# Decay origin, wait placement and layer-norm placement in the attention part of a fused FFN, gated linear attention, FFN layer

## The diff under test

It does three things. First, TensorE's waits for a block: those in front of each of the four families are taken out and one set stands in front of the whole block (`block_waits`); waits that a later one in the same engine's order covers are dropped (`v_hmid`, `v_st` and `v_hp1` for most pairs, and the evacuations of wq and wk), and the wait of `from_state` for `intra` rides on its first matmul. Second, the decays are counted from a chunk's first token: `scan`'s result goes straight into the two exponentials on ScalarE, the subtraction of the value at the chunk's middle (`ALU.subtract` on 128x512 F32, DVE), the small exponential `E1` (ScalarE) and the product `Fc` (DVE) are gone, and the state is scaled by `E2` itself. Third, x's layer norm for the next group moves: statistics and centring from the fifth and sixth head pair of a group to the second, scaling from the seventh to the third, where it stands ahead of `scale_q`; in the last group statistics and centring move from the third pair to the second and scaling from the fourth to the third. The load of x for the group after and its squares on ScalarE move with it, the squares to the last four pairs of a group.

```diff
@@ -36,23 +36,19 @@
 
     if i <= 17:
         return i
-    if i < F2:
-        return 2 * i - 17
     return 2 * i - 18 if i <= F2 + 1 else i + 16
 
 
 def ly(a):
-    return 18 + 2 * a if a < NG - 2 else 19 + 2 * a
+    return 19 + 2 * a
 
 
 def norm_at(N):
 
     a, j = N // NJ, N % NJ
-    if a == NG - 1:
-        return {2: ("x", F2), 3: ("y", a - 1)}.get(j)
     if j == 3 and a >= 1:
         return ("y", a - 1)
-    return ("x", A0 + a + 1) if j == 4 else None
+    return ("x", A0 + a + 1) if j == 1 else None
 
 
 def xa_slot(z):
...
@@ -423,17 +417,14 @@
             for z in range(4):
                 xaload(z)
             for a in range(NG):
+                xbload(A0 + a + 2)
                 if a >= 1:
                     for m in range(NJ):
                         z = NJ * (a - 1) + m
                         xastore(z)
                         if m >= 1:
                             xaload(z + 3)
-                        if m == (1 if a == NG - 1 else 5):
-                            xbload(A0 + a + 2)
                     xaload(NJ * a + 3)
-                else:
-                    xbload(A0 + a + 2)
             for z in range(NN - 4, NN):
                 xaload(z)
             for z in range(NN - NJ, NN):
@@ -623,22 +614,7 @@
                     n = mm(p[:, :], col(W[0]["wo"], k, m), yraw[a % 2][:, tile(k)], start=(k == 0), stop=(k == NJ - 1))
                 n.then_inc(t_o, 1)
 
-            def x_free(N):
-
-                if N >= 2:
-                    e.wait_ge(v_st, N - 1)
-                if N >= 3:
-                    e.wait_ge(v_hmid, N - 2)
-                    if (N - 3) // NJ < NG - 1:
-                        e.wait_ge(v_h, N - 2)
-
             def intra(N):
-
-                if N == 0:
-                    e.wait_ge(evF[5], FU1 // 6)
-                else:
-                    e.wait_ge(a_y, N)
-                e.wait_ge(v_st, N + 1)
                 j = N % NJ
                 for b in range(4):
                     for c in range(2):
@@ -651,12 +627,6 @@
                 i.then_inc(t_yi, 1)
 
             def scores(N):
-                for kind in ("Q", "K"):
-                    n = AU[kind, N]
-                    e.wait_ge(evA[n % 3], n // 3 + 1)
-                if N == 0:
-                    for b in (3, 4):
-                        e.wait_ge(evF[b], FU1 // 6)
                 qn, kn = q[N % 4], k_[N % 3]
                 for b in range(4):
                     for hh in range(2):
@@ -671,10 +641,6 @@
             def products(N, first):
 
                 a, j = N // NJ, N % NJ
-                if j % 4 == 0:
-                    n = AU["V", NJ * a + j + 3]
-                    e.wait_ge(evA[n % 3], n // 3 + 1)
-                e.wait_ge(s_kt[N % 3], 16 * (N // 3 + 1))
                 for b in range(4):
                     for c in range(2 if a < NG - 1 else 1):
                         for hh in range(2):
@@ -687,8 +653,6 @@
 
             def from_state(N):
 
-                e.wait_ge(t_yi, N + 1)
-                e.wait_ge(v_hp1, N + 1)
                 for b in range(4):
                     for c in range(2):
                         for hh in range(2):
@@ -697,12 +661,42 @@
                             r = slice(64 * hh, 64 * hh + 64)
                             i = mm(PY[c][r, 64 * b:64 * b + 64], hp[N % 4][r, s0:s0 + 64], q[N % 4][r, t0:t0 + 64],
                                    start=False, stop=(b == 3), tile_position=(64 * hh, 64 * hh))
+                            if b == c == hh == 0:
+                                i._wait_ge(t_yi, N + 1)
                 i.then_inc(t_y, 1)
 
+            def block_waits(N):
+
+                if N >= 3:
+
+                    if (N - 3) // NJ < NG - 1:
+                        e.wait_ge(v_h, N - 2)
+                    else:
+                        e.wait_ge(v_hp1, N - 2)
+                elif N == 2:
+                    e.wait_ge(v_st, 1)
+                    n = AU["K", 1]
+                    e.wait_ge(evA[n % 3], n // 3 + 1)
+                else:
+                    for kind in ("Q", "K"):
+                        n = AU[kind, 0]
+                        e.wait_ge(evA[n % 3], n // 3 + 1)
+                    for b in (3, 4):
+                        e.wait_ge(evF[b], FU1 // 6)
+                if N == 3:
+                    e.wait_ge(evF[5], FU1 // 6)
+                elif N > 3:
+                    e.wait_ge(a_y, N - 3)
+                if 2 <= N < NN + 2:
+                    M = N - 2
+                    if M % 4 == 0:
+                        n = AU["V", NJ * (M // NJ) + M % NJ + 3]
+                        e.wait_ge(evA[n % 3], n // 3 + 1)
+                    e.wait_ge(s_kt[M % 3], 16 * (M // 3 + 1))
+
             def block_of(N):
 
-                if N - 2 < NN:
-                    x_free(N)
+                block_waits(N)
                 if N >= 3:
                     intra(N - 3)
                 if N - 1 < NN:
@@ -908,19 +902,15 @@
 
 
             def decays(N):
-                e.wait_ge(v_M, N + 1)
+                e.wait_ge(v_lam, N + 1)
                 if N > 0:
                     n = AU["K", N - 1]
                     e.wait_ge(evA[n % 3], n // 3 + 1)
-                e.activation(ep[:], la[:], AF.Exp, scale=-1.0).then_inc(a_epos, 1)
-                e.activation(em[:], la[:], AF.Exp).then_inc(a_eneg, 1)
-                if N >= 2:
-                    e.wait_ge(v_f, N - 1)
+                e.activation(ep[:], lam[:], AF.Exp, scale=-1.0).then_inc(a_epos, 1)
+                e.activation(em[:], lam[:], AF.Exp).then_inc(a_eneg, 1)
                 j, h = N % NJ, (N // NJ) % 2
                 now, then = 8 * (2 * j + h), 8 * (2 * j + 1 - h)
-                ends = la[:, 0:512].rearrange("p (b c t) -> p c b t", b=4, c=2)[:, :, :, HC - 1]
-                e.activation(E1[:, 8 * (N % 2):8 * (N % 2) + 8].rearrange("p (b c) -> p b c", c=2),
-                             bct(lam[:])[:, :, :, HC // 2 - 1], AF.Exp, scale=-1.0)
+                ends = lam[:, 0:512].rearrange("p (b c t) -> p c b t", b=4, c=2)[:, :, :, HC - 1]
                 e.activation(E2[:, now:now + 8].rearrange("p (b c) -> p b c", c=2)[:, :, 1],
                              ends[:, 0], AF.Exp, scale=-1.0)
                 e.activation(E2[:, then:then + 8].rearrange("p (b c) -> p b c", c=2)[:, :, 0],
@@ -930,7 +920,7 @@
                 n = AU["G", N]
                 e.wait_ge(t_g, N + 1)
                 if N > 0:
-                    e.wait_ge(a_A, N)
+                    e.wait_ge(v_lam, N)
                 e.activation(la[:], P[n % 3][:, :], AF.Exp, scale=-1.0).then_inc(evA[n % 3], 1)
                 e.wait_ge(evA[n % 3], n // 3 + 1)
                 e.activation(la[:], la[:], AF.Ln, bias=oneb[:]).then_inc(a_la, 1)
@@ -981,24 +971,21 @@
                     ln_rstd(L)
                 if N >= 3:
                     y_evac(N - 3)
-                if ln and a == NG - 1:
-                    ln_nm(L, v_app, 4 * (F2 + j - 2))
-                elif ln and ln[0] == "y":
-                    ln_nm(L, v_app, 4 * (A0 + a) + 4)
+                if ln and ln[0] == "y":
+                    ln_nm(L, v_app, 4 * (A0 + a + 2))
                 elif ln:
-                    ln_nm(L, v_yn, 4 * a)
+                    if a >= 2:
+                        e.wait_ge(v_yn, 4 * (a - 1))
+                    ln_nm(L, v_app, 4 * (A0 + a + 1))
                 if N + 1 < NN:
                     g_evac(N + 1)
                 if ln:
                     ln_rs(L)
                 if extras(N) and extras(N)[0][0] == "V":
                     v_evac(extras(N)[0][1])
-                if a == NG - 1 and j % 6 < 2:
-                    for m in range(4 * (j % 6), 4 * (j % 6) + 4):
-                        squares(F2 + j // 6, m)
-                elif 1 <= a < NG - 1 and j < 4:
-                    squares(A0 + a + 1, 2 * j)
-                    squares(A0 + a + 1, 2 * j + 1)
+                if j >= 4:
+                    squares(A0 + a + 2, 2 * j - 8)
+                    squares(A0 + a + 2, 2 * j - 7)
 
             i = F2
             L, Ly = lx(i + 1), ly(NG - 1)
@@ -1211,10 +1198,6 @@
                 if N > 0:
                     e.wait_ge(a_A, N)
                 e.tensor_tensor_scan(lam[:], resetm[:], la[:], 0.0, ALU.mult, ALU.add).then_inc(v_lam, 1)
-                e.wait_ge(v_lam, N + 1)
-                ch = lambda ap: ap.rearrange("p (r t) -> p r t", t=HC)
-                e.tensor_tensor(ch(la[:]), ch(lam[:]), ch(lam[:])[:, :, HC // 2 - 1:HC // 2].to_broadcast([128, 8, HC]),
-                                ALU.subtract).then_inc(v_M, 1)
 
             def scale_q(N):
                 n = AU["Q", N]
@@ -1237,14 +1220,10 @@
                 return ap.rearrange("p (b v) -> p b v", b=4)
 
             def factor(N, c):
-                f = Fc[:, 8 * (N % 3):8 * (N % 3) + 8].rearrange("p (b c) -> p b c", c=2)
+
+                now = 8 * (2 * (N % NJ) + (N // NJ) % 2)
```

(28 more changed lines are left out.)

## The program it belongs to

```python
def _layernorm(x): ...                      # mean and variance over D = 1024, eps 1e-5
def ffn(x, W_r, W_k, W_v, mu_r, mu_k):      # x: (32, 2048, 1024)
    x_prev = concatenate([zeros, x[:, :-1]], axis=1)
    xr = mu_r * x + (1 - mu_r) * x_prev
    xk = mu_k * x + (1 - mu_k) * x_prev
    r = sigmoid(xr @ W_r.T)
    return r * (square(relu(xk @ W_k.T)) @ W_v.T)

def attn(x, Wq, Wk, Wv, Wg, Wo, gamma, beta):   # 16 heads of 64
    q, k, v = (split_heads(x @ W.T) for W in (Wq, Wk, Wv))
    a = sigmoid(split_heads(x @ Wg.T))
    # for each head, over the tokens t, h is 64x64 and starts at 0:
    #   h = a_t[:, None] * h + k_t[:, None] * v_t[None, :]
    #   y_t = q_t @ h
    y = layernorm(y, gamma, beta)
    return y @ Wo.T

x = x + 0.5 * ffn(_layernorm(x))
x = x + attn(_layernorm(x))
x = x + 0.5 * ffn(_layernorm(x))
```

## Baseline

| quantity | value |
|---|---|
| time before, median of 3 runs | 2766.83 us (2765.41 to 2768.34) |
| profiled execution, its own time | 2767.41 us |
| its span, slowest core (cores 2757.3 to 2765.9) | 2765.9 us |
| PE (matmul) busy | 2705.8 us, 98% |
| DVE busy | 2033.9 us, 74% |
| ACT busy | 1368.1 us, 49% |
| granted TensorE clock, all cores | 0.997 to 0.998 |
| first wq projection of pair 0 to the second FFN's fourth wkf tile | 737.9 to 2066.6 us |
| start of a wq projection (8 matmuls) to start of wk, typical | 1463.95 to 1465.68, 1.73 us |
| TENSOR_TENSOR_SCAN on DVE, one | 1223 ns |
| scale_q, scale_k, mask on DVE, one each | 691, 690, 691 ns |
| three state updates, hp first part, y squares on DVE, one each | 415 to 426 ns |
| variance row of a layer norm on DVE, one | 426 ns |
| centring or scaling of x or y on DVE, 128x1024, one of four | 685 ns |
| o_add on DVE, one (two in each of a group's last four pairs) | 745 ns |

### Its profile

How to read it: one execution, slowest core, us unless ns; L and a number is a source line. 1 busy time by engine, 2 the same in 40 slices (tenths; PEclk the granted TensorE clock), 3 DMA queues, 4 the chain that set the end, 5 groups by cost and what they waited for, 6 DMA issues and landing times.

```text
span 2765.9 us, 63293 instructions; the slowest of 8 cores (2757.3 to 2765.9 us)
## 1 busy us (share of the span) xinstructions
PE 2705.8 (98%) x21644; PEld 1281.9 (46%) x21644; DVE 2033.9 (74%) x3439; ACT 1368.1 (49%) x2846; POOL 218.3 (8%) x365
## 2 busy tenths in 40 slices
PE   6999999999999999999999999999999999999999
PEld 2444444444444444444444444444444444444444
DVE  5777777777577777777777777777787777777775
ACT  4545555455454455444455444455434455455551
POOL 1000000000001101111101111101111000000000
PEclk9999999999999999999999999999999999999999
DMA  9857886685424323344233343233474445454452
GB/s 146 187 110 190 185 162 151 148 157 134 104 32 89 83 48 76 78 91 91 62 67 72 84 91 89 55 65 76 89 200 138 121 117 137 107 137 132 98 138 92
DMA packets 218452, 306.13 MB, mean 111 GB/s; under 512 B 77856, under 2 KB 127008, under 8 KB 217120
## 3 DMA queue, kind: packets, MB, share of 16 engines
q0 software_dynamic: 79632, 134.26, 25.2%
q1 hardware_dynamic: 138512, 167.81, 22.8%
HBM read 243.32 MB, written 109.05 MB: 127 GB/s over the span
## 4 chain that ended last, share of the span: by engine, by line
PE 91%; DVE 4%; issue 2%; DMA 2%; ACT 0%; DVEq 0%; POOL 0%; ACTq 0%; POOLq 0%; SPq 0%
PE P L448 91%; DVE s_xb L1047 1%; DMA s_W_wkf<-wkf 1%; DVE s_lam L1213 1%; DVE s_xa L1322 0%; DMA s_kT<-s_k 0%; DMA s_xa<-x 0%; DVE s_hmid L1278 0%; DVE s_hp L1282 0%; DVE s_ysq L1301 0%; DVE s_xk L1073 0%; DVE s_la L1216 0%; DVE s_d L1065 0%; DVE s_xr L1077 0%; DVE s_yraw L1307 0%
## 5 line engine op out<-in xcount | busy, mean ns | idle before, releaser
L448 PE MATMUL P<-s_xk,s_W_wkf 128*128 128x512 bf16 x2048 | 455.4, 381 | 6.7 <-DMA s_W_wkf<-wkf 6.4
L448 PE MATMUL P<-s_kact,s_W_wvf 128*128 128x512 bf16 x2048 | 447.4, 379 | 2.5 <-DVE s_tr L1093 1.9
L448 PE MATMUL P<-s_xr,s_W_wr 128*128 128x512 bf16 x2048 | 448.6, 379 | 0.6 <-DVE s_xr L1077 0.6
L833 ACT ACTIVATE s_kr<-P 128x512 bf16<-128x512 f32 x256 | 149.4, 596 | 388.4 <-PE P L448 343.0
L1093 DVE SCALAR_TENSOR_TENSOR s_tr<-P,s_s 128x512 bf16<-128x512 f32 x256 | 176.4, 692 | 197.8 <-PE P L448 187.4
L448 PEld LDWEIGHTS P<-s_kact,s_W_wvf 128*128 128x128 bf16 x2048 | 200.2, 98 | 244.3 <-issue 3.8
L448 PEld LDWEIGHTS P<-s_xk,s_W_wkf 128*128 128x128 bf16 x2048 | 198.5, 98 | 246.5 <-issue 10.7
L448 PEld LDWEIGHTS P<-s_xr,s_W_wr 128*128 128x128 bf16 x2048 | 200.1, 98 | 241.8 <-issue 1.8
L448 PE MATMUL P<-s_xn,s_W_wk 128*128 128x512 bf16 x1024 | 243.5, 381 | 12.0 <-DVE s_xa L1322 11.4
L840 ACT ACTIVATE s_s<-P 128x512 bf16<-128x512 f32 x256 | 148.8, 597 | 196.8 <-PE P L448 196.4
L448 PE MATMUL P<-s_xn,s_W_wq 128*128 128x512 bf16 x1024 | 243.6, 381 | 2.5 <-DVE s_q L1225 2.5
(11 more groups left out here) (102 smaller groups left out, 3363.8 us busy)
## 6 DMA issues: line engine op xcount, KB each, us to landing
s_xres<-x SPq DMA_DIRECT2D x64, 1024.0 KB, 8.0
s_xb<-x POOLq DMA_DIRECT2D x96, 512.0 KB, 8.3
x<-s_xres SPq DMA_DIRECT2D x32, 1024.0 KB, 7.1
s_xa<-x POOLq DMA_DIRECT2D x128, 256.0 KB, 4.0
x<-s_xa POOLq DMA_DIRECT2D x128, 256.0 KB, 3.8
o<-s_xres SPq DMA_DIRECT2D x32, 1024.0 KB, 5.9
s_W_wkf<-wkf POOLq DMA_DIRECT2D x1, 2048.0 KB, 23.1
s_W_wr<-wr POOLq DMA_DIRECT2D x1, 2048.0 KB, 35.3
```

The source lines that it names most:

```text
L448: return e.matmul(*args, skip_group_check=True, **kw)
L833: e.activation(kr[m % 2][:], P[n % 6][:, :], AF.Relu).then_inc(evF[n % 6], 1)
```

## Measured

The kernel now needs 2.8% less time.

| | before | after |
|---|---|---|
| median of all four executions, slowest core | 2767.59 us | 2689.57 us |
| ratio of times, 95% interval | | 0.9719 (0.9696 to 0.9741) |
| profiled execution: span | 2765.9 us | 2686.2 us |
| PE busy, share of the span | 98% | 99% |
| DVE busy | 2033.9 us | 1920.2 us |

Nearly every kernel here has some executions in which one die's clock is lower, so the times from here on are medians of the others: 2688.7 us for the changed kernel, 2766.8 us for the one before. The kernel before was measured again beside the experiments, and took 2768.5 us with the first four and 2765.6 us with the last two; a difference between kernels of different comparisons is therefore uncertain by about 2 us.

What follows compares the result with a forecast made beforehand. TensorE was taken to set the time, with DVE following with some slack. From 2766.8 us, 15 us for the block and 9 us for DVE's o_add waits were taken off, giving 2743 us, range 2722 to 2760.

Steps and rivals of the forecast that it cites:

- both terms: Shorter blocks of small matmuls on TensorE, 15 us, and less TensorE waiting for DVE's o_add, 9 us.
- The bound: Whole span, attention part too: TensorE, busy 98%, sets the time; DVE follows with slack except in pairs with o_add.
- The block: Four families of small matmuls after wk: moving and merging waits saves 0.12 us in each of 128 blocks, 15 us.
- the floor: Block of small matmuls: the two quick steps give 0.21 us for a family, so four need 0.84 us.
- the share: Block of small matmuls: a quarter of the 0.47 us excess, 0.12 us, is saved by moving and merging waits.
- What was put down as staying: Block of small matmuls: the rest of the 0.47 us excess, the switch of tile shapes and back, stays.
- DVE's part: DVE loses decay work and the layer norm leaves o_add pairs: 9 of TensorE's 11.4 us waiting for o_add go.
- A sum: DVE's work in the fullest head pair falls from 10.5 us to 9.7, against some 10.4 for TensorE.
- The contrary case: Third pair of 16 groups: x's scaling delays scale_q, wq bank held some 2 us, 2790 us; slower overall: chance 0.05.
- ScalarE's small exp: Decay work on ScalarE: the small exponential that is removed lies off the path; no gain counted.

## Afterwards

### Why the prediction was wrong: direction and parts right, both terms too small

The main cause of the 78 us is the place of TensorE's wait instructions (each waits for one semaphore, an instruction of its own in TensorE's order). Standing between the block's four families of sixteen 64x64 matmuls they stretched each block from 0.77 to 1.14 us and more, though nearly all of their semaphores were up already. With the new wait placement alone, and DVE's old work, the kernel took 2719.3 us against 2768.5, 49 us less; with the old waits put back into the changed kernel it took 2738.8 against 2688.7, 50 us more. With the old number of waits, all in front of the block, it took 2696.2 us, so 43 of the 50 us are the place and the rest goes with the seven waits that the change spares. That the same semaphores can be waited for ahead of the block at so little cost also shows that they were up. Differences of 2 us or less between these times mean nothing.

- The bound. The prediction said that TensorE sets the time and DVE follows with some slack. That held: TensorE is busy for 99% of the span after, and scale_q and scale_k wait for it.

- The block, forecast 15 us, measured 49 to 50. The mechanism was right, and the term was mis-sized at two steps. First, the floor: the two quickest steps between families in one pair of before (0.24 and 0.18 us) were averaged to 0.21 us for a family, as if they held no cost. Both had waits in them, two and one. Free of them a family takes 0.13 to 0.15 us, so the three steps between families had 0.80 - 0.40 = 0.40 us in excess by the means before and after. Second, the share: of the excess of 0.47 us that the prediction counted, it took a quarter as recoverable, a figure with nothing behind it. Nearly all of what lay between families was recoverable. What was put down as staying did stay: the 0.09 us lost in front of the block and the 0.37 us of the last family before wg are the same after.

- What a wait costs there. It isn't a fixed price. In the changed kernel one added wait instruction in front of the second family cost nothing and one in front of the third 0.05 us, 8.6 us of time for both; the five or six of before cost 0.37 us a block. At the third family a single old wait went with a step of 0.18 us and two with 0.29, against 0.13 with none. In front of the block, behind the 128x512 matmuls of wk, seven more cost nothing in 80 of the 95 blocks that start right behind wk; the other 15 lost 0.13 to 0.66 us each, 4 us in all, for a cause that isn't shown. Carried by the first matmul of a family, the two added waits cost nothing (2687.8 us). The Trainium skill, page "Perfetto Trace Analysis", section "Per-engine timelines", has a picture that fits: a matmul with its semaphore wait is pushed to a wait queue and the sequencer decodes on, while an instruction of the sequencer's own holds the next fetch until it is done. The runs agree with it in the zero cost of the carried waits. The fetch itself is in no trace, so this is the likely reason and not a shown one, and why several waits cost more than in proportion stays open.

- DVE's part, forecast 9 us, measured 30 where the old waits stay (2768.5 to 2738.8) and 31 on top of the new ones (2719.3 to 2688.7). The place of x's layer norm gave 21 us alone (2747.7 us), the decays by difference 9. The step that failed was to take TensorE's idle time for o_add, 11.4 us, as all that DVE cost it, and a part of that as the gain. These two lines are the timeline of PE before, around one such wait:

```profile
1443.10 1.89 PE L448 MATMUL P<-s_xn,s_W_wq 128*128 128x512 bf16 x8
1445.64 0.59 PE L448 MATMUL P<-s_xn,s_W_wk 128*128 128x512 bf16 x2 [0.66 <-DVE s_xa L1322]
```

  wk starts 2.54 us after wq instead of 1.73: 0.81 us are lost and the row says 0.66. A matmul's modelled end lies behind the start of its successor (0.38 us against steps of 0.22), so an idle time counted from that end is short by some 0.15 us each time. Smaller losses show in no row at all: with the new wait placement alone, a second pair in each of 14 groups took 2.00 us from wq to wk, 0.27 more than the rest, and neither its line nor the row of waits has an idle time for it. The distances between starts show the loss: 0.115 us a pair, 15 us for this step, nearly all of it the layer norm's place (0.106). In the block 0.03 to 0.055 us a pair, by the core, were late signals of DVE, 4 to 7 us, and in wg some 3 us: none of it was in the sum. The matmuls that spread a mean gave 3 us, with the waits changed alone and with the layer norm moved alone, so that share can't be put down to either. A sum was wrong beside it: DVE's work in its fullest pair was said to fall from 10.5 us to 9.7, which takes off the decays alone. In the changed kernel no pair has both o_add and a layer norm's centring or scaling, and by the same durations its fullest pair has 8.6 us.

- The contrary case, x's scaling ahead of scale_q holding the wq bank for some 2 us in each group, did not come. With the layer norm moved alone TensorE waited 1.0 us in all for scale_q in the attention part. The third pair has no o_add; that this is why DVE has the 2.7 us to spare is argued from the order of its work and was not tested.

- The forecast that ScalarE's small exp is off the path was not tested by itself.

### What to carry to other kernels

Between short matmuls a wait instruction can cost although its semaphore is up, and here several close together cost more than in proportion. Put one covering set ahead of the run, behind long matmuls, drop waits that a later one implies, and let a matmul carry what must stay inside. Size such a gain against a run without any waits, not against the quickest step in sight, which may hold a wait too. Read TensorE's losses from the distances between starts of equal work, since its idle rows leave out the overlap with the modelled end and the short losses altogether.

### What the runs showed of the hardware

- Sixteen 64x64 matmuls on the array's quarters follow each other every 0.13 us as a family (8 ns apiece), 0.15 for the one behind the 128x512 tiles; the step from the start of the last family to a 128x512 projection is 0.37 us in nearly every pair of every kernel, with or without waits.
- A single wait instruction on a raised semaphore between two families cost 0.00 us at one place and 0.05 at the next, in jumps of up to 0.2 us, and two waits carried by matmuls cost nothing. Two in a row at that next place went with a step of 0.29 us against 0.13 without any.
- Sped up alone, TensorE ran into DVE a little more: with only the waits changed the step from wq to wk grew by 0.03 us a pair. Even so the parts add up: 49 us for the waits alone and 30 for the rest alone, 79 us together.
